# Rows for the experts sent one tile at a time between the low parts of GELU

## The diff under test

A send now handles one tile, and in a chunk the loop makes one low part, then sends one tile, and so on. The wait that confirms the sends comes behind the loop, ahead of the next chunk's feature parts. The first four tiles, ahead of chunk 0's result, are sent as before.

```diff
-            def send(i, count):
-
-                for q in range(count):
-                    t = SEND * i + q
-                    wait_count(dve, scattered[q], 32 * i)
-                    v.tensor_scalar(SENDROW[q][:, 0:D].unsqueeze(1), X[:, ds(t, 1), :], MV[:, ds(t, 1), 0],
-                                    LN[:, 1, ds(t, 1)], ALU.subtract, ALU.mult).then_inc(send_ready, 1)
-                    v.tensor_copy(SENDROW[q][:, D:ROW].unsqueeze(1), TOKENS[:, ds(t, 1), :]).then_inc(send_ready, 1)
-                    v.tensor_copy(POS32[:, q, :].unsqueeze(2), POSI[:, :, ds(t, 1)]).then_inc(send_ready, 1)
-                dve.wait_ge(send_ready, 3 * (SEND * i + count))
+            def send(i, q):
+                t = SEND * i + q
+                wait_count(dve, scattered[q], 32 * i)
+                v.tensor_scalar(SENDROW[q][:, 0:D].unsqueeze(1), X[:, ds(t, 1), :], MV[:, ds(t, 1), 0],
+                                LN[:, 1, ds(t, 1)], ALU.subtract, ALU.mult).then_inc(send_ready, 1)
+                v.tensor_copy(SENDROW[q][:, D:ROW].unsqueeze(1), TOKENS[:, ds(t, 1), :]).then_inc(send_ready, 1)
+                v.tensor_copy(POS32[:, q, :].unsqueeze(2), POSI[:, :, ds(t, 1)]).then_inc(send_ready, 1)
 
             def shared_chunk(c, tiles=0):
-                if tiles:
-                    send(c - 1, tiles)
                 for j in range(NF // 2):
                     shared_gelu_low(c, j)
+                    if j < tiles:
+                        send(c - 1, j)
+                if tiles:
+                    dve.wait_ge(send_ready, 3 * (SEND * (c - 1) + tiles))
                 if last(c):
...
             feat_parts(2)
-            send(0, SEND)
+            for q in range(SEND):
+                send(0, q)
+            dve.wait_ge(send_ready, 3 * SEND)
             add_shared(0)
```

## What the kernel has to compute

```python
x = x + gnn(layernorm(x))
y = layernorm(x)
shared = gelu(y @ W1s + b1s) @ W2s + b2s            # 256 -> 1024 -> 256, for every node
mask = ...                                           # weights of the best 2 of 8 experts, 0 for the others
routed = sum over e of mask[e] * (gelu(y @ W1p[e] + b1p[e]) @ W2p[e] + b2p[e])
x = x + shared + routed
```

## Where the time went without the edit

| | before |
|---|---|
| time, median of 3 runs | 2429.86 us (2429.8 to 2432.04) |
| the profiled execution's own time | 2431.66 us |
| span of its profile | 2429.9 us |
| TensorE (PE) busy | 2226.6 us, 92% |
| VectorE (DVE) busy | 1263.7 us, 52% |
| ScalarE (ACT) busy | 1229.5 us, 51% |
| GpSimd (POOL) busy | 1145.7 us, 47% |
| mean granted TensorE clock | 0.962 |
| TensorE waiting at L1271 for low parts of L1772 | 42.1 us, 23 times |

### Its profile

The page is one execution under the profiler, slowest core; times in us unless marked ns, Lnnn a source line. Parts: engine busy times, 40 slices in busy tenths (PEclk is TensorE's granted clock), DMA queues, the critical chain, the costliest instruction groups (busy, mean ns, idle before and its releaser), DMA issues. The chain is left out here.

```text
span 2429.9 us, 40706 instructions
## 1 busy us (share of the span) xinstructions
PE 2226.6 (92%) x13600; PEld 1909.5 (79%) x13601; DVE 1263.7 (52%) x2956; ACT 1229.5 (51%) x2160; POOL 1145.7 (47%) x1008
## 2 busy tenths in 40 slices
PE   1789999999989999999997787888999999999997
PEld 1566666666668777777775787887999999999997
DVE  7676676676634333333336464555445454555443
ACT  2676666666634444444433544444544454444443
POOL 2627777777720477777750237761013232323222
PEclk9999999999989999999998578999999999999998
DMA  6368888888875788888869003330033332333222
GB/s 135 106 204 280 265 252 269 261 256 264 261 256 167 241 274 276 271 278 274 271 213 248 2 30 104 91 90 21 21 87 79 78 76 47 78 78 79 45 44 35
DMA packets 188520, 389.22 MB, mean 160 GB/s; under 512 B 30893, under 2 KB 114655, under 8 KB 187528
## 3 DMA queue, kind: packets, MB, share of 16 engines
q0 software_dynamic: 86560, 219.08, 33.1%
q1 hardware_dynamic: 75478, 137.24, 18.2%
q10 hardware_dynamic: 26386, 31.68, 4.1%
HBM read 276.40 MB, written 111.41 MB: 160 GB/s over the span
## 5 line engine op out<-in xcount | busy, mean ns | idle before, releaser
L679 POOL DMA_INDIRECT gathered_parts<-table,gnn x720 | 734.6, 1020 | 419.7 <-issue 182.6
L1136 PE MATMUL PS<-parts,counts 125*125 125x512 f32 x3000 | 906.6, 406 | 4.3 <-DVE parts L1503 2.4
L1136 PEld LDWEIGHTS PS<-parts,counts 125*125 125x125 f32 x3000 | 542.7, 187 | 115.5 <-DVE parts L1503 2.6
L1577 DVE TENSOR_SCALAR slot_hot<-gnn 128x125 fp32r<-128x125 f32 x720 | 218.9, 306 | 384.3 <-PE PS L1152 383.1
L755 POOL DMA_INDIRECT out<-H,TOKEN x104 | 186.1, 1790 | 451.6 <-DVE TOKEN L1833 418.7
L847 ACT CAST staged_counts<-PS 128x500 uint8<-128x500 f32 (+1 forms) x390 | 241.0, 625 | 169.7 <-PE PS L1072 167.2
L996 ACT ACTIVATE FT<-PS,B 128x256 f32<-128x256 f32 x416 | 174.5, 474 | 301.2 <-PE PS L1311 293.0
L1325 PE MATMUL PS<-weight,slot_gelu_parts 128*128 128x256 f32 x2496 | 311.8, 284 | 8.2 <-DVE slot_gelu_parts L1815 8.2
L1325 PEld LDWEIGHTS PS<-weight,slot_gelu_parts 128*128 128x128 f32 x2496 | 302.1, 190 | 10.1 <-DVE slot_gelu_parts L1815 10.1
L1311 PE MATMUL PS<-slot_feat_parts,weight 128*128 128x256 f32 x2496 | 308.2, 283 | 0.5 <-issue 0.5
L1311 PEld LDWEIGHTS PS<-slot_feat_parts,weight 128*128 128x128 f32 x2496 | 303.0, 190 | 1.1 <-issue 1.1
(11 more groups left out here) (230 smaller groups left out, 2501.3 us busy)
## 6 DMA issues: line engine op xcount, KB each, us to landing
kept_counts<-staged_counts SPq DMA_DIRECT2D x30, 781.2 KB, 5.6
table<-parts SPq DMA_DIRECT2D x50, 448.0 KB
slots<-gnn ACTq DMA_DIRECT2D x54, 265.0 KB, 5.4
H<-slots SPq DMA_DIRECT2D x51, 265.0 KB, 2.8
z<-gnn SPq DMA_DIRECT2D x100, 125.0 KB, 3.9
restaged_counts<-kept_counts SPq DMA_DIRECT2D x15, 781.2 KB, 6.9
staged_counts<-kept_counts SPq DMA_DIRECT2D x15, 781.2 KB, 6.8
gathered_parts<-table,gnn POOLq DMA_INDIRECT x720, 4.5
```

Of the source, the lines that this page charges most:

```text
L679: nc.gpsimd.indirect_dma_start(out=GATHERED[:, q % RING, s % PER, :].bitcast(F32), out_offset=None, in_=tables[layer], in_offset=bass.Indi ...
L1136: t = nc.tensor.matmul(sum_psum[0][i % 2], A32[0:NODE, h, :], H2[0:NODE, h, :], start=h == 0, stop=False)
L1577: v.tensor_scalar(HOT[:, n % HOTS, 0:NODE], IOTAN, DREL[:, s:s + 1], None, ALU.is_equal)\
```

## Timing with the edit

The kernel became 1.0% faster: 2405.14 us (2403.93 to 2408.86) against 2429.83 us (2422.46 to 2432.04) in the same comparison, a ratio of 0.99 with a 95% interval of 0.9879 to 0.9922. The forecast was 2403.5 us. The profile after is of the slowest of its four runs.

A forecast was written before the change was run, and what follows sets the result against it. TensorE was taken to set the pace, held up by VectorE. Savings of 23 + 6 less charges of 1.7 and 1 gave about 26 us saved, so 2403.5 us, range 2398 to 2413 us.

The forecast's parts named there:

- The held chunks: Chunks 3 to 13: five are held by the fourth tile's scatter wait; freeing them saves 4.6 us each, 23 us in all.
- Chunk 2: Chunk 2: three scatter waits still fall between low parts, so about 6 us of TensorE's 9.69 us wait come back.
- The late last low part: Each chunk: tiles sent between low parts fit VectorE's gaps; the last low part is charged 0.15 us a chunk, 1.7 us.
- GpSimd does not become the limit: GpSimd in each chunk: eight scatters at about 1.48 us take 11.9 us, just below a chunk.
- The block of VectorE in chunk 14: VectorE's 13.73 us block while GpSimd splits the first expert's weights may fall worse on the low parts; charged 1 us.
- The way to the other side: Scatters late in every chunk: TensorE stalls some 4.4 us in each of eleven chunks, ending near 2450 us; slower given 0.04.

## Review

### Why the prediction was right, and where its terms missed

The main cause of the gain: before, VectorE waited for the scatters of the fourth tile's row buffer to land ahead of all four low parts of a chunk, 16.8 us in chunks 3 to 13, and TensorE waited for those low parts and ran slowly behind the wait. The change took that wait from ahead of them; it fell to 1.2 us, and the stretch from chunk 2 to chunk 15 from 204.18 to 182.20 us. That it was the late scatters, not VectorE's work, was shown by scattering each tile once rather than twice in the kernel before: with nothing moved on VectorE, chunks 3 to 13 went from 14.4 to 12.24 us each and the kernel to 2401.35 us from 2427.03 us.

Point by point, the forecast of 26 us and 2403.5 us against the profile:

- The held chunks. The forecast was that five of the chunks 3 to 13 are held by this wait, at 4.6 us over a chunk that is not, 23 us. Against eleven unheld chunks of 12.27 us, 135.0 us, the kernel before lost 158.16 - 135.0 = 23.2 us there, and all five are gone. Right.
- Chunk 2. About 6 us were to come back with three scatter waits left between its low parts; 23.12 - 17.66 = 5.46 us came. Right but for 0.5 us.
- The late last low part, charged 0.15 us a chunk, 1.7 us in all. It cost 138.23 - 135.0 = 3.2 us, about 0.33 us in each chunk that sends four tiles: this term was sized at half. The tiles were to fit the gaps in which VectorE waits for ScalarE, but ahead of the last low part there is no such gap: ScalarE makes its last two high parts back to back (1.12 us for both). The third tile's rows stand there; with that tile behind the last low part TensorE's final 36 matmuls took 4.51 us instead of 4.86, and a chunk 12.25 us.
- "GpSimd does not become the limit", by 1.48 us a scatter and 11.9 us a chunk (eight times 1.48 is 11.84). The working of this step was wrong, although the time did not show it. The price was that of a short scatter (1.18 us and a gap of 0.30). In the kernel before, the 84 scatters of chunks 3 to 13 already took 1.27 us on average and up to 1.69 us, and after the change the mean was 1.26 us. With the gap, eight take about 12.5 us, more than an unheld chunk of 12.27 us. GpSimd just kept up because the step above had missed too and the chunks lasted 12.60 us: in chunks 3 to 13 it had 3.3 us of idle time that did not end on its own issuing. With the third tile moved too, chunks of 12.25 us outran it, and from the eleventh on the wait for the fourth tile's buffer made the next feature parts late; only 2.0 us of 3.5 were gained. With the fourth tile alone moved, the wait went to the buffers of the tiles still ahead of the low parts, and TensorE's wait behind it reached 3.23 us.
- The block of VectorE in chunk 14, charged 1 us for a worse place. It cost 26.31 - 22.90 = 3.41 us. In the timelines the last tiles are now sent later in their chunk, and GpSimd's split of the first expert's weights began 4.45 us into chunk 14 instead of 1.42 us. It fell on the first low part instead of on the add to X, TensorE waited 12.08 us instead of 9.68, and the 48 matmuls behind it took 8.64 us instead of 7.63. With 5.2 us of the split left out the wait was 6.80 us. The extra 1.0 us of the matmuls does not follow from the longer wait: with the fourth tile alone moved TensorE waited 12.07 us there and they took 7.44 us.

With the terms as measured the sum is 23.2 + 5.46 - 3.2 - 3.41 = 22.0 us, not 26. The medians differ by 24.7 us. The rest of the program, which the change does not touch, took 2218 to 2230 us in six profiles, so the 2.7 us between are not assigned to anything. The terms came to about 4 us less than forecast, and the forecast lay only 1.6 us from the measured time because the rest made up for part of it; that is luck.

The way to the other side, scatters late in every chunk and three waits between low parts, near 2450 us, did not come about: VectorE's waits for scatters are 1.2 us in eleven chunks. The margin was small. In chunk 4 the last scatter from the fourth tile's buffer was issued at 1488.51 us and landed 3.8 us later, and the buffer was written again 4.06 us after that issue.

### What to carry to other kernels

Where an engine executes in program order, place a wait for something slow behind the work that the bottleneck engine is about to need, and check what stands between the operations that it needs, even if it is short: 0.6 us of row building in the last gap cost 0.33 us of TensorE a chunk. After a wait is taken away, work out the next resource's time for a round with the mean of its durations in the trace, not with its shortest; here GpSimd, which in eleven chunks before had waited 29.8 us for VectorE, was all but full after a gain of 1%. Look also at what follows the last transfer: its end sets when the next long operation of a neighbouring engine starts, and what that falls on.

### What the runs showed of the hardware

A single low part on VectorE took 13.28 us, where 0.68 is usual, while GpSimd ran two casts and two subtractions over whole weight tiles without a gap (3.74 and 8.94 us). With the subtractions replaced by copies (7.47 us in all) it took 8.00 us. In the kernel before it was an add to X, 13.73 us beside the same GpSimd work. In all three profiles the VectorE operation ended about 0.55 us behind the last of the four GpSimd instructions. The Trainium skill, "SBUF — State Buffer", section "SBUF: two separate sides", says that a VectorE operation with two SBUF inputs and a GpSimd instruction that reads SBUF contend for one port pair: the one that starts first holds it for its whole instruction, and the other is fully blocked. The traces agree that VectorE was blocked fully. But VectorE's operation was recorded as starting first, by 0.06 to 0.50 us, and the block lasted over four instructions of GpSimd, and that measurement decides here.

TensorE ran slowly after a long wait. Three stretches of the kernel after: within a chunk of 12.60 us, during the wait of chunk 14, and behind it. Then two of the kernel before, each behind a wait of 3.24 us in a held chunk. Columns: stretch, its length, busy time and instructions of PE, PEld, DVE, ACT and POOL, granted clock, DMA share, GB/s.

```profile
1500.00:1508.90 8.90, 8.36 (x66) 7.74 (x66) 5.71 (x18) 5.10 (x10) 7.03 (x7) 1.00 0.38 100
1614.00:1627.00 13.00, 1.07 (x10) 0.88 (x8) 13.00 (x2) 4.16 (x8) 12.41 (x4) 0.71 0.08 21
1627.15:1635.63 8.48, 8.47 (x49) 8.48 (x49) 2.58 (x5) 0.00 (x0) 0.00 (x0) 0.64 0.00 0
```

```profile
1499.87:1508.33 8.46, 8.46 (x49) 8.46 (x50) 2.94 (x5) 0.00 (x0) 5.78 (x5) 0.65 0.31 81
1587.59:1594.88 7.29, 7.29 (x48) 7.29 (x49) 2.93 (x5) 0.00 (x0) 5.78 (x5) 0.77 0.30 79
```

The granted clock was 1.00 (2.4 GHz) in the chunk of 12.60 us and 0.64 on average behind the wait of 12.08 us, a mix of the levels 1.2 and 2.4 GHz. So a wait of TensorE cost more than its length: the 48 matmuls took 8.64 us, against 1.87 + 4.51 = 6.38 us in an unheld chunk. Behind the two equal waits of 3.24 us the clock was 0.65 and 0.77 and the matmuls took 8.62 and 7.46 us, so the length of the wait alone does not set the loss; what sets it is not shown. This is how a held chunk with a wait of 3.24 us lost 4.0 to 5.2 us before. Over chunks 3 to 13 the mean granted clock rose from 0.91 to 1.00 with the change.
